# Third routed run's products written by tile and gathered back during the fourth; second loop's input gathers issued up to 24 tiles ahead

**Profiler page.** One profiled execution on the slowest core, in us unless ns is written; L12 is line 12 of the kernel. 1 busy time (PEld: TensorE's weight loads), 2 busy tenths in 40 slices (PEclk: granted clock), 3 DMA queues, 4 the chain that ended last, 5 costly groups with the idle time before them and its releaser, 6 DMA issues.

```text
span 389.4 us, 8183 instructions
## 1 busy us (share of the span) xinstructions
PE 317.6 (82%) x2281; PEld 283.6 (73%) x2281; DVE 219.5 (56%) x808; ACT 147.7 (38%) x435; POOL 241.0 (62%) x237
## 2 busy tenths in 40 slices
PE   2546999999787999998854799998896899898770
PEld 2445989998676888877743687887785799798760
DVE  6771783222192898975684658888749522521213
ACT  2462565443323323223651333232256354343320
POOL 3216677777786777782228386868664477777730
PEclk9999999999968999999975889999999999999985
DMA  7627787776661322223038423232335586976605
GB/s 211 132 108 207 209 257 249 208 218 187 194 228 60 101 69 85 76 85 90 20 130 287 134 67 89 64 90 66 103 108 168 185 238 189 314 209 189 192 33 162
DMA packets 44201, 58.52 MB, mean 150 GB/s; under 512 B 6776, under 2 KB 38016, under 8 KB 44160
## 3 DMA queue, kind: packets, MB, share of 16 engines
q1 hardware_dynamic: 36832, 41.22, 36.2%
q0 software_dynamic: 5888, 12.07, 9.9%
q10 hardware_dynamic: 1440, 4.72, 3.3%
HBM read 46.58 MB, written 11.40 MB: 149 GB/s over the span
## 4 chain that ended last, share of the span: by engine, by line
PE 39%; POOL 20%; DVE 15%; DMA 13%; issue 7%; ACT 4%; SPq 1%; ACTq 0%; POOLq 0%; DVEq 0%
PE bank L576 14%; PE bank L604 9%; POOL xs L439 7%; POOL kv L470 7%; PE bank L636 6%; DMA xs<-rows_scr,row_from 6%; POOL y_scr L447 6%; DMA y_scr<-y_sb,row_i 2%; DMA back<-y_scr 2%; PE bank L588 2%; DVE at_lane L1006 2%; PE bank L521 2%; PE bank L532 2%; DVE hid L1032 2%; DMA consts_sb<-consts 1%
## 5 line engine op out<-in xcount | busy, mean ns | idle before, releaser
L576 PE MATMUL bank<-xs_t,w_up 128*128 128x128 f32 x1104 | 150.6, 288 | 9.5 <-DVE hid L1032 5.5
L576 PEld LDWEIGHTS bank<-xs_t,w_up 128*128 128x128 f32 x1104 | 140.1, 202 | 17.5 <-DVE hid L1032 6.6
L447 POOL DMA_INDIRECT y_scr<-y_sb,row_i x92 | 91.3, 993 | 53.3 <-ACT y_sb L779 34.7
L439 POOL DMA_INDIRECT xs<-rows_scr,row_from x92 | 89.8, 976 | 48.0 <-issue 22.4
L1032 DVE TENSOR_TENSOR hid<-silu,bank 128x384 f32<-128x384 f32 x92 | 50.7, 551 | 93.4 <-PE bank L576 88.6
L604 PE MATMUL bank<-w_sb,hid 128*128 x552 | 82.1, 287 | 3.9 <-DVE own L1107 1.8
L604 PEld LDWEIGHTS bank<-w_sb,hid 128*128 128x128 f32 x552 | 72.0, 199 | 7.4 <-issue 5.8
L767 ACT ACTIVATE silu<-bank 128x384 f32<-128x384 f32 x92 | 45.1, 490 | 59.9 <-PE bank L576 56.8
L775 ACT ACTIVATE xs_t<-bank 128x128 f32<-128x128 f32 x92 | 25.3, 276 | 48.9 <-PE bank L588 48.8
L636 PE MATMUL bank<-kv,consts_sb 128*128 128x288 f32 x128 | 38.0, 420 | 3.9 <-POOL kv L470 3.6
L779 ACT ACTIVATE y_sb<-bank 128x128 f32<-128x128 f32 x92 | 25.5, 277 | 41.1 <-PE bank L604 39.8
(11 more groups left out here) (103 smaller groups left out, 295.6 us busy)
## 6 DMA issues: line engine op xcount, KB each, us to landing
w_up<-in_L_ffn_w_dram SPq DMA_DIRECT2D x184, 176.0 KB
rows_scr<-rows ACTq DMA_DIRECT2D x8, 512.0 KB, 3.9
back<-y_scr SPq DMA_DIRECT2D x14, 256.0 KB, 4.0
xs<-rows_scr,row_from POOLq DMA_INDIRECT x92
y_scr<-y_sb,row_i POOLq DMA_INDIRECT x92
x_sb<-in_L_attn_x_dram SPq DMA_DIRECT2D x4, 256.0 KB, 4.3
w_sb<-in_L_ffn_w_dram SPq DMA_DIRECT2D x2, 512.0 KB, 7.0
out_dram<-x_sb SPq DMA_DIRECT2D x8, 128.0 KB, 2.5
```

Of the source, the lines that this page charges most:

```text
L439: g.indirect_dma_start(xs[:, n % RING, :], None, rows_scr[b], bass.IndirectOffsetOnAxis(ap=row_from[:, b, j:j + 1], axis=0)).then_inc(xs_i ...
L447: g.indirect_dma_start(y_scr[b], bass.IndirectOffsetOnAxis(ap=row_i[:, b, j:j + 1], axis=0), y_sb[:, b, j, :], None).then_inc(y_out[b], 16)
L576: ins = pe.matmul(up_bank[:, c * P:(c + 1) * P], w_up[:, n % W_RING, w, c * P:(c + 1) * P], xs_t[:, n % XT_RING, :], start=True, stop=True)
```

**Starting point.**

- time, median of 3: 389.07 us (386.22, 389.16, 389.07)
- profiled execution: 391.23 us
- its span: 389.4 us
- PE busy: 317.6 us (82%)
- GpSimd busy: 241.0 us (62%)
- VectorE busy: 219.5 us (56%)
- ScalarE busy: 147.7 us (38%)
- 92 gathers into xs, by GpSimd: 89.8 us, 976 ns each
- 92 scatters into y_scr, by GpSimd: 91.3 us, 993 ns each
- chain that ended last: PE 39%, POOL 20%, DVE 15%, DMA 13%, issue 7%

**Computes.**

```python
def ffn(x):                                   # x: [2048, 128]
    scores = softmax(x @ gate_w.T)            # 8 experts
    sel = top_k(scores + expert_bias, 2)
    routed = x[token_idx] * top_scores_sorted[:, None]      # rows sorted by expert
    for e in range(8):
        out_rows_of_e = (silu(xe @ w1[e]) * (xe @ w3[e])) @ w2[e]   # hidden size 352
    return zeros.at[token_idx].add(routed_out)

x = x + 0.5 * ffn(layernorm(x))
x = x + attention(layernorm(x), wq, wk, wv, wo)   # rope, relu, cumulative sums of k*v and of k
x = x + 0.5 * ffn(layernorm(x))
```

**Patch.** Run 2's products are no longer scattered. ScalarE writes them with plain DMAs, four tiles at a time, to a DRAM area y_slots in slot order. During run 3's turns (24 to 39 of the loop) GpSimd gathers them back into token order with one indirect DMA a turn, 16 in all (8 token tiles x 2 experts), by row numbers that VectorE works out with one more small operation in the routing of run 2. The plain loads of run 2's products on the DMA queue of SyncE go, and its four combines move from turns 29 to 32 to turns 34, 38, 42 and 45. The ring of gathered tiles grows from 8 to 24, and in the second loop the gathers are issued further ahead: for turn i below 23, up to tile min(2i+7, 24+i), and from turn 23 all, as far as routing allows (run 3's tiles only when its routing is done, in turn 17). The first combine stage of batch 1 is moved from ahead of the second loop into its turn 0. The rest (separate semaphores for statistics, waits on PSUM copies) keeps the order sound.

```diff
-RING = 8
+RING = 24
+WRITTEN = (2,)
+Y_PIECE = 4
...
+    def tiles_fetched(r, i):
+        if r == 0:
+            return min(i + LEAD + 1, RUN)
+        if i < NT:
+            return min(2 * max(0, i) + LEAD + 1, RING + i)
+        return RUN
+    def products_spread(r, i):
+        if i == RUN:
+            return RUN
+        return i - 1
+    def spread(r, upto):
+        while spread_to < r * RUN + upto:
+            if spread_to // NT not in WRITTEN:
+                order.append(("spread", spread_to))
+            spread_to += 1
...
             order.append(("down", r, i))
-            fetch(min(r * RUN + i + LEAD + 1, (r + 1) * RUN))
+            order.extend(moved.get(i, ()))
+            spread(r, products_spread(r, i))
+            fetch(r * RUN + tiles_fetched(r, i))
...
-            stages(1, COMBINE, COMBINE + AHEAD)
...
+    moved = {NT + 1 + i: [("fetch_back_one", 2, i)] for i in range(PAIRS)}
     for g in range(GROUPS):
-        beside[NT + 1 + BACK + g, 1] = [lambda g=g: order.append(("combine", BATCH, g))]
+        beside[NT + 11 + 4 * g - (g == GROUPS - 1), 1] = [lambda g=g: order.append(("combine", BATCH, g))]
...
-            weights(RUN, RUN + at[0])
-            load_back(2)
-            weights(RUN + at[0], 2 * RUN)
+            weights(RUN, 2 * RUN)
...
+            def fetch_back(s, i):
+                if i == 0:
+                    g.wait_ge(S["y_written"], 16 * Y_PIECES * (WRITTEN.index(s) + 1))
+                t, k = divmod(i, TOPK)
+                at = k * TB + t
+                g.indirect_dma_start(back[:, 0, t, k, :], None, y_slots,
+                                     bass.IndirectOffsetOnAxis(ap=slot_row[:, at:at + 1], axis=0)
+                                     ).then_inc(y_fetched[t // TG], 16)
...
                     act.activation(y_sb[:, s % BATCH, j, :], YT[:, 0:D], ACT.Copy).then_inc(S["ysb_ok"], 1)
+                    if s in WRITTEN and (j == NT - 1 or (j % Y_PIECE == 0 and j > 0)):
+                        j0, j1 = ((j - Y_PIECE, j) if j < NT - 1 else (j - j % Y_PIECE, NT))
+                        act.wait_ge(S["ysb_ok"], s * NT + j1)
+                        act.dma_start(y_lanes[:, j0 * D:j1 * D],
+                                      y_sb[:, s % BATCH, j0:j1].rearrange("p t d -> p (t d)")).then_inc(S["y_written"], 16)
...
             def combine(s, i):
-                dve.wait_ge(y_back[b][i], 16 * (s // BATCH + 1))
+                dve.wait_ge(*back_in(s, i))
```

**After the run.** Change in run time: +2.4%.

The changed kernel takes 397.45 us (396.45 to 399.67, 4 runs) against 388.22 us for the kernel before beside it (386.22 to 389.16): a ratio of 1.0243, 95% interval 1.0193 to 1.0294. Timed a second time beside the kernel before it took 397.09 us against 390.39 us, 1.0159 (1.0119 to 1.0198). It is slower, by 6.7 us in one pair and 9.2 us in the other. The two profiled executions, 391.23 and 396.45 us, are 5.2 us apart; their spans are 389.4 and 394.7 us.

A forecast was written before the change was run, and what follows sets the result against it. The prediction took GpSimd's indirect DMAs behind run 3's routing as the bound: +7.3 us for more starts, -1.8 us in the attention turns, +5.5 us in sum, from 389.07 to 394.5 us, range 387.5 to 398.5 us.

The forecast's parts named there:

- The bound: Second loop after run 3's routing: GpSimd bounds it, two indirect DMAs a turn taking 2.56 us against TensorE's 2.12 us.
- The count: Behind run 3's routing: 62 DMA starts, 78.1 us, instead of 53; the last scatter starts 7.3 us later.
- The longer lead: Second loop: the longer ring moves none of run 3's gathers ahead of the end of its routing.
- The attention turns: Second gather mostly replaces the scatter ahead of kv; only one kv, behind turn 9, finds no DMA ahead: 1.8 us saved.
- The same term in the sum: Attention turns: the -1.8 us in the total, from the one kv that finds no DMA ahead of it.
- the other side: Rival in the attention stretch: eight turns shrink from 6.4 to about 5.5 us, -7 us, ending at 388 us; no separate chance.
- The combines' stall: Second loop: combines waiting for gathers back stall VectorE and TensorE a few us, but GpSimd's queue hides that.
- The total: Whole kernel: +7.3 - 1.8 = +5.5 us, from 389.07 to 394.5 us.

The follow-up runs named there:

- run 3: Not a follow-up kernel: the fourth run inside the kernel, turns 24 to 39 of the second loop; its gathers wait for its routing, done in turn 17.

**Why the kernel became slower, and what the prediction had right and wrong.**

The main cause: once the fourth run's routing is done, the end is set by how many indirect DMAs GpSimd still has to issue, and the change raised that number from 53 (23 gathers, 30 scatters) to 62 (23 gathers, 16 gathers back, 23 scatters). The DMAs start 1.275 us apart with nothing between them but a 0.30 us issue gap, from 305.51 to 383.26 us, 77.75 us, where before the stretch took 70.8 us: 11.5 us for nine more DMAs, less 4.5 us of waits that the kernel before had there. With 8 of the 16 added gathers left out, 54 remained, they took 67.4 us, and the kernel took 387.13 us instead of 397.09 us: 10.0 us for 8 DMAs. TensorE's stall behind the combines shrank with them, but with that stall alone taken away (all four combines behind the loop, 62 DMAs as before) the kernel took 398.14 us. So it is the number of DMAs. The rule ends where TensorE is the slower: with all 16 gathers back left out, 46 DMAs took 62.5 us instead of 57 us, and the kernel 382.81 us (389.97 us for the kernel before beside it).

- **The bound.** The prediction said that GpSimd bounds the end of the second loop at two indirect DMAs a turn, 2.56 us, against TensorE's 2.12 us. This held. The timeline calls a DMA_INDIRECT busy for 0.95 to 1.03 us; the last scatter started at 383.26 us and in the chain its transfer ended 2.23 us later. The page "Perfetto Trace Analysis" of the Trainium skill, section "DMA Instruction — SWDGE (GPSIMD)", says that the profiled end of such a DMA is when its last descriptor is written and not when the data has moved; the trace agrees in that the profiled 0.97 us ended well before the 2.23 us to the landing.
- **The count.** The prediction had 62 starts behind the routing and 78.1 us for them; there were 62, in 77.75 us. The 7 DMAs fewer over the whole kernel come from where GpSimd had time to spare: 16 scatters left the turns ahead of 305 us, and it now stands idle for 20.06 us just ahead of the stretch, where before it was 4.63 us; behind 305 us, 7 scatters went and 16 gathers came.
- **The longer lead.** The prediction said that the fourth run's gathers cannot move ahead of its routing, so the ring of 24 tiles brings them no earlier. This held: the first started at 305.51 us, after 20.06 us of waiting for the rows that routing makes.
- **The attention turns.** The prediction said that a second gather takes the scatter's place ahead of kv (GpSimd's product of k and v in the attention), and that only one kv finds no DMA ahead, for 1.8 us. The mechanism was right: the last kv waits 1.58 us for its input qk instead of for a DMA. The size was wrong. The two rows below are the last two kv of the kernel before, 6.33 us apart; in the changed kernel they start at 263.64 and 269.14 us, 5.50 us apart, so that kv gained 0.8 us, because its own input then became the last wait.

```profile
263.98 2.18 POOL L470 TENSOR_TENSOR kv<-qk,v 128x1152 f32<-128x1152 f32 x1
...
270.31 2.19 POOL L470 TENSOR_TENSOR kv<-qk,v 128x1152 f32<-128x1152 f32 x1
```

- **The same term in the sum.** In the first trace of the changed kernel the stretch did begin 1.7 us earlier (305.51 against 307.19 us), near the predicted 1.8 us. That is in part luck, as only 0.8 us of it come from the last kv. The six traces of kernels with two gathers a turn, alike up to that point, began it between 305.40 and 307.49 us, 306.3 us in the mean, 0.9 us earlier than the one trace of the kernel before. The term should have been about 0.9 us.
- **Room that the prediction priced only as a rival.** It named 388 us as the other side, if the attention turns shrank from 6.4 to 5.5 us without the scatters. They did not, since the gathers took their place. With one gather a turn there, as before, the eight kv took 42.5 us instead of 45.4 us and the kernel 394.57 us instead of 397.09 us. So about 2.5 us of the changed kernel's time are the price of gathering ahead early, for tiles that TensorE did not need early; the size is rough, as the four executions of that kernel ranged from 393.4 to 397.14 us. In the kernel before no scatter in these turns waited for its product, only for issue gaps. And 5.5 us a turn were out of reach there: with one gather a turn TensorE was busy for 30.65 of 30.65 us in five of these turns, 6.1 us each.
- **The combines' stall.** The prediction said that combines waiting for gathers would hold up VectorE and TensorE by a few us and that GpSimd's queue would hide it. TensorE waited 8.2 us for VectorE in that stretch. With all four combines put behind the loop these waits went, and the kernel took 398.14 us: no gain. This held too, though with nothing to spare: one scatter, at 370.48 us, got its product only within the issue gap ahead of it.
- **The total.** The prediction gave +5.5 us. The spans of the two traces differ by 5.3 us (7.0 us more in the stretch, less 1.7 us), the medians by 9.2 us in the first pair and by 6.7 us in the second. With 0.9 us in place of 1.8 us the sum gives +6.4 us, near the second pair. The forecast of 394.5 us was 3 us under the measured 397.45 us. What made the first pair 9.2 us stays open; the kernel before was 2.2 us faster beside it (388.22 against 390.39 us) at almost the same time of the changed one (397.45 and 397.09 us), and its profiled execution (391.23 us) lay above all of its timed ones there, so its traced stretch may be longer than usual. One trace of it cannot show this.

**What to carry to other kernels.**

Count an engine's instructions by stretch: GpSimd issued 7 DMAs fewer in all and 9 more where it was the bound, and the kernel lost 6.7 to 9.2 us. A longer lead is worth something only if what it fetches exists before the bound stretch begins; here it brought nothing forward there and cost about 2.5 us ahead of it. A stall of one engine can be covered by another's full queue: 8.2 us of TensorE's waits went away and the time stayed. And a run that removes two suspects at once settles nothing alone: leaving out 8 gathers took the stall with it, so the kernel with the stall alone removed was needed.

**What the runs showed of the hardware.**

Issued back to back, a gather or scatter of 128 rows costs GpSimd nearly the same from start to start whichever way it goes, 1.25 to 1.27 us for nearly all gathers of input rows and 1.27 to 1.32 us for scatters in the changed kernel, 1.27 us in the mean: 77.8 to 78.2 us for 62 in five traces, 67.4 us for 54. The DMA engines are not the limit: from 379 to 383 us of the changed kernel, where the starts are 1.27 us apart as elsewhere, they were busy for 0.15 of the time. By the page "DMA: Bandwidth & Descriptors" of the Trainium skill, section "Anatomy of one DMA — SWDGE (gpsimd) path", one such DMA takes about 2.0 us plus bytes / 436e3, an estimate of 2.15 us for 64 KB; the last scatter, with the DMA engines busy for 0.16 of the time, took 2.23 us, which agrees, while a gather back under load took 3.54 us (351.20 to 354.74 us in the chain). The same section calls the making of descriptors "small, variable"; here GpSimd is busy for 0.95 to 1.03 us and has 0.30 us of gap a DMA, and that set the end of the kernel.

A stall also shows in TensorE's granted clock. In windows around the wait for the second combine, which ended at 356.17 us (first the stretch, then busy times of PE, PEld, DVE, ACT and POOL, the granted clock, DMA share, GB/s), the changed kernel has

```profile
351.00:355.00 4.00, 2.66 (x24) 2.46 (x23) 0.24 (x1) 1.72 (x5) 2.93 (x3) 1.00 0.77 227
355.00:359.00 4.00, 2.83 (x13) 2.83 (x14) 1.63 (x4) 0.28 (x1) 3.04 (x4) 0.62 0.18 55
359.00:369.00 10.00, 10.00 (x90) 10.00 (x90) 2.98 (x6) 4.89 (x14) 7.77 (x8) 0.98 0.67 201
```

Around the end of this wait of 2.5 us the clock was 0.62 of full speed in the mean of 4 us, partly at 1.2 instead of 2.4 GHz: the first 6 matmuls of up took 1.65 us, where such a group took 0.83 us before the wait. It too cost nothing here, as TensorE caught up with GpSimd by 370.48 us.
